# A fused layer: query projection and gate/up matmuls in separate stages, attention scores evacuated by VectorE

## The diff under test

There are three parts. Query stage: the interleaving is gone; the query units run by themselves, with two PSUM buffers for the unit and separate ones for sums and rotation, and the gate/up units of the first half run afterwards in the same code as those of the second half. Some tiles of the rotary embedding are float32 in place of bfloat16, also in the key stage. Attention: VectorE copies each score chunk from PSUM to a float32 tile of four pairs in SBUF (with the mask added where there is one), and ScalarE takes the exponential from there. The copy of the row sums and of the broadcast reciprocal moves from ScalarE to VectorE, and the normalisation of a head is done after the work of the next head.

```diff
@@ query stage
-                    t1 = sb("p2_t1", [128, 1024], BF16)
+                    t1 = sb("p2_t1", [128, 1024], F32)
+                    t2 = sb("p2_t2", [128, 1024], F32)
-                    qps = SP.enter_context(nc.psum_tensor("p2_qps", [128, 1024], F32))
-                    post_ps = SP.enter_context(nc.psum_tensor("p2_post", [128, 1024], F32))
-                    gps = SP.enter_context(nc.psum_tensor("p2_gps", [128, 1024], F32))
-                    ups = SP.enter_context(nc.psum_tensor("p2_ups", [128, 1024], F32))
+                    qps = SP.enter_context(nc.psum_tensor("p2_qps", [128, 2 * 1024], F32))
+                    sums_ps = SP.enter_context(nc.psum_tensor("p2_sums", [4, 1024], F32))
+                    rot_ps = SP.enter_context(nc.psum_tensor("p2_rot", [128, 1024], F32))
...
                             tensor.wait_ge(cH.h, u + 1)
-                            tensor.wait_ge(cE.h, u + 1)
...
                             tensor.wait_ge(cN1.h, u + 1)
-                            tensor.wait_ge(cF.h, u + 1)
...
-                            for ev, idx in events:
-                                if ev == "p2":
...
-                                    if u >= 1:
-                                        _post(tensor, u - 1)
...
-                                else:
-                                    ic = idx
...
+                            for u, (h, hh) in enumerate(qunits):
+                                tensor.wait_ge(cWp[h % 2].h, 16 * (h // 2 + 1))
+                                if u >= 2:
+                                    tensor.wait_ge(cH.h, u - 1)
...
+                                mm.then_inc(cM.h, 1)
+                                cM.inc()
+                                if u >= 1:
+                                    _post(tensor, u - 1)
                             _post(tensor, len(qunits) - 1)
@@ feed-forward stage
-                        if hh == 1:
-                          with ExitStack() as SS:
+                        with ExitStack() as SS:
@@ attention, TensorE
                                     if pr >= 2 and ich % 2 == 0:
-                                        tensor.wait_ge(eEx.h, base_eEx + pr - 1)
+                                        tensor.wait_ge(eEv.h, base_eEv + pr - 1)
...
-                                    if j == 2 and h >= 1:
-                                        tensor.wait_ge(eSm.h, base_eSm + h)
-                                        mm = tensor.matmul(
-                                            rb_ps[:, 0:512], onesr[:, :],
...
                                         if jj == 0 and h >= 1:
-                                            tensor.wait_ge(eSm.h, base_eSm + h)
+                                            tensor.wait_ge(eSv.h, base_eSv + h)
...
                                 mm2.then_inc(eAV.h, 1)
                                 eAV.inc()
+                                if h >= 1:
+                                    bcast(tensor, h - 1)
+                            bcast(tensor, NH - 1)
@@ attention, VectorE
+                            def sums_evac(vector, hb):
+                                vector.wait_ge(eAV.h, base_eAV + hb + 1)
+                                vector.tensor_copy(
+                                    sums_sb[0:1, (hb % 2) * 512:(hb % 2) * 512 + 512],
+                                    sm_ps[0:1, 0:512]).then_inc(eSv.h, 1)
+                                eSv.inc()
+
+                            def tail(vector, hb):
+                                vector.wait_ge(eB2.h, base_eB2 + hb + 1)
+                                vector.tensor_copy(
+                                    rb_sb[:, (hb % 2) * 512:(hb % 2) * 512 + 512],
+                                    rb_ps[:, 0:512])
+                                vector.drain()
+                                vector.tensor_tensor(
+                                    ogs[:, hb * 512:(hb + 1) * 512],
+                                    o_ps[:, (hb % 2) * 512:(hb % 2) * 512 + 512],
+                                    rb_sb[:, (hb % 2) * 512:(hb % 2) * 512 + 512],
+                                    ALU.mult).then_inc(eNo.h, 1)
+                                eNo.inc()
+
                             for h in range(NH):
+                                if h >= 1:
+                                    sums_evac(vector, h - 1)
                                 for j in range(nch):
+                                    pr = ich // 2
+                                    if pr >= 4 and ich % 2 == 0:
+                                        vector.wait_ge(eEx.h, base_eEx + pr - 3)
+                                    vector.wait_ge(eC.h, base_eC + ich + 1)
+                                    po = (pr % 2) * 1024 + (ich % 2) * 512
+                                    so = (pr % 4) * 1024 + (ich % 2) * 512
                                     if j >= 4 * g:
+                                        op = vector.tensor_tensor(
+                                            scr[:, so:so + 512], sc_ps[:, po:po + 512],
+                                            masks[:, k * 512:(k + 1) * 512], ALU.add)
+                                    else:
+                                        op = vector.tensor_copy(
+                                            scr[:, so:so + 512], sc_ps[:, po:po + 512])
...
+                                if h >= 1:
+                                    tail(vector, h - 1)
@@ attention, ScalarE
-                                    scalar.activation(
-                                        ptb[:, j0 * 512:(j0 + 2) * 512],
-                                        sc_ps[:, po:po + 1024], AF.Exp,
...
-                                scalar.copy(sums_sb[0:1, so:so + 512], sm_ps[0:1, 0:512])
...
-                                scalar.copy(rb_sb[:, so:so + 512], rb_ps[:, 0:512]
-                                            ).then_inc(eBE.h, 1)
+                                    scalar.wait_ge(eEv.h, base_eEv + pr + 1)
+                                    scalar.activation(
+                                        ptb[:, j0 * 512:(j0 + 2) * 512],
+                                        scr[:, (pr % 4) * 1024:(pr % 4) * 1024 + 1024],
+                                        AF.Exp,
...
+                                if h >= 1:
+                                    recip_chain(scalar, h - 1)
+                            recip_chain(scalar, NH - 1)
```

More of the change, by code:

```diff
@@ L592, in build_program @@
                     cSp = [sem("cSpa"), sem("cSpb")]
[L593 to L607, removed]
                     with nc.Block("p2") as block:
+                        qunits = [(h, hh) for h in range(NH) for hh in range(2)]
                         @block.sync
@@ L630, in _ @@
                         def _(gpsimd):
-                            for hh0 in range(2):
+                            for h in range(NH):
+                                if h >= 2:
+                                    gpsimd.wait_ge(cM.h, 2 * (h - 1))
                                 gpsimd.dma_start(
-                                    out=wbuf[:, hh0 * E:hh0 * E + E],
-                                    in_=_ap(wq_h, hh0 * E * 128,
+                                    out=wbuf[:, (h % 2) * E:(h % 2) * E + E],
+                                    in_=_ap(wq_h, h * E * 128,
@@ L669, in _post @@
+                                ).then_inc(cWp[h % 2].h, 16)
+                                cWp[h % 2].inc(16)
                         def _post(tensor, u):
@@ L709, in _ @@
                         def _(tensor):
[L710 to L713, removed]
-                                    if u >= 1:
-                                        _post(tensor, u - 1)
[L716 to L722, removed]
-                                            mm = tensor.matmul(
[L724 to L730, removed]
-                                    ic = idx
-                                    tensor.wait_ge(aWp[ic % 2].h, 32 * (ic // 2 + 1))
-                                    if ic >= 1:
-                                        tensor.wait_ge(aSi.h, ic)
-                                    gw_ = gwb[:, (ic % 2) * E:(ic % 2) * E + E]
-                                    for ec in range(NEC):
-                                        for q4 in range(2):
-                                            tensor.matmul(
-                                                gps[:, q4 * 512:(q4 + 1) * 512],
-                                                gw_[:, ec * 128:(ec + 1) * 128],
-                                                xn_cols(ec, FHH * 1024 + q4 * 512, 512),
-                                                start=(ec == 0), stop=(ec == NEC - 1))
-                                    if ic >= 1:
-                                        tensor.wait_ge(aH.h, ic)
-                                    uw_ = uwb[:, (ic % 2) * E:(ic % 2) * E + E]
-                                    for ec in range(NEC):
```

(184 more changed lines are left out.)

114 lines of the change are left out of this document (25 added, 89 removed).

## The computation

```python
xn = layernorm(x)
q = rope(rms_norm(xn @ Wq.T, q_norm_w))   # 16 heads of 128
k = rope(rms_norm(xn @ Wk.T, k_norm_w))   # 4 key/value heads
v = xn @ Wv.T
# low-rank bias of rank 32 for 12 heads; 4 of them made symmetric
bias = (Rq @ Rk^T [+ its transpose, halved]) * graph_scale
attn = softmax(causal(q @ k^T / sqrt(128) + bias))
s = (attn @ v) @ Wo.T
h = silu((xn @ gate_w.T) * gate_s) * ((xn @ up_w.T) * up_s)   # 5632 wide
g = silu((h @ down_w.T) * down_s)
y = x + s * g
```

## Where the time went without the edit

| what | us |
|---|---|
| median of two timed runs | 5541.24 (5389.88 to 5692.6) |
| the profiled execution's own time | 5352.95 |
| its span, slowest core | 5351.0 |
| TensorE busy | 4211.3 (79%) |
| ScalarE busy | 1017.1 (19%) |
| VectorE busy | 778.4 (15%) |
| spans of the 8 cores | 5309.9 to 5351.0 |

### Profiler output for the unedited kernel

One profiled execution on the slowest core, in us unless ns is written; L12 is line 12 of the kernel. 1 busy time (PEld: TensorE's weight loads), 2 busy tenths in 40 slices (PEclk: granted clock), 3 DMA queues, 4 the chain that ended last, 5 costly groups with the idle time before them and its releaser, 6 DMA issues. The chain is left out here.

```text
span 5351.0 us, 38137 instructions; the slowest of 8 cores (5309.9 to 5351.0 us)
## 1 busy us (share of the span) xinstructions
PE 4211.3 (79%) x15274; PEld 1512.0 (28%) x15274; DVE 778.4 (15%) x888; ACT 1017.1 (19%) x1052; POOL 315.9 (6%) x311
## 2 busy tenths in 40 slices
PE   2667577777777777989999988577979979997884
PEld 1222222322222223434444433111111111111333
DVE  7032111111111110000000000021111110011005
ACT  2111111111111110000000000133333332334112
POOL 0000000000000000001111100000000000000000
PEclk9978788888888888999999999655565565557995
DMA  3211644433334333448778544400000000000448
GB/s 127 36 12 16 114 46 47 43 43 40 42 39 45 42 42 57 75 75 79 74 76 79 63 76 78 116 11 23 7 22 4 5 22 3 4 3 27 78 68 274
DMA packets 546941, 285.71 MB, mean 53 GB/s; under 512 B 456787, under 2 KB 528468, under 8 KB 540244
## 3 DMA queue, kind: packets, MB, share of 16 engines
q0 software_dynamic: 498480, 162.55, 28.0%
q1 hardware_dynamic: 48292, 120.72, 6.8%
HBM read 395.44 MB, written 50.33 MB: 83 GB/s over the span
## 5 line engine op out<-in xcount | busy, mean ns | idle before, releaser
L970 PE MATMUL p_dps<-p_hfm,p_dwb 128*128 128x512 bf16 x2816 | 626.5, 386 | 83.4 <-ACT p_gout L988 60.7
L1293 ACT ACTIVATE p_ptb<-p_sc,st_bnegb 128x1024 bf16<-128x1024 f32 x320 | 351.9, 1115 | 644.0 <-DVE p_sc L1265 338.8
L970 PEld LDWEIGHTS p_dps<-p_hfm,p_dwb 128*128 128x128 bf16 x2816 | 278.3, 99 | 432.0 <-issue 114.5
L1185 PE MATMUL p_sc<-p_qg,p_kfm 128*128 128x512 bf16 x640 | 342.6, 544 | 51.4 <-DMA p_qg<-sp_q 51.4
L738 PE MATMUL p_gps<-xn_fm,p_gwb 128*128 128x512 bf16 x1408 | 315.2, 382 | 33.1 <-ACT p_sg L814 32.3
L1224 PE MATMUL p_o<-p_ptb,p_vsb 128*128 128x512 bf16 x448 | 255.2, 570 | 102.5 <-ACT p_ptb L1293 102.5
L898 PE MATMUL p_gps<-xn_fm,p_gwb 128*128 128x512 bf16 x1408 | 312.4, 380 | 21.9 <-DMA p_uwb<-wu 21.9
L723 PE MATMUL p_qps<-xn_fm,p_wbuf 128*128 128x512 bf16 x1024 | 288.7, 452 | 38.1 <-DMA p_wbuf<-wq 38.1
L905 PE MATMUL p_ups<-xn_fm,p_uwb 128*128 128x512 bf16 x1408 | 311.1, 379 | 0.0
L748 PE MATMUL p_ups<-xn_fm,p_uwb 128*128 128x512 bf16 x1408 | 311.1, 379 | 0.0
L1265 DVE TENSOR_TENSOR p_sc<-p_sc,p_masks 128x512 f32<-128x512 f32 x256 | 174.3, 697 | 755.8 <-PE p_sc L1192 373.3
(11 more groups left out here) (152 smaller groups left out, 2925.2 us busy)
## 6 DMA issues: line engine op xcount, KB each, us to landing
p_gwb<-wg POOLq DMA_DIRECT2D x88, 512.0 KB, 6.6
p_uwb<-wu POOLq DMA_DIRECT2D x88, 512.0 KB, 8.4
p_dwb<-wd POOLq DMA_DIRECT2D x88, 512.0 KB, 5.9
p_xt<-x SPq DMA_DIRECT2D x32, 1024.0 KB, 8.0
y<-p_outb SPq DMA_DIRECT2D x16, 1024.0 KB, 11.6
p_wbuf<-wq POOLq DMA_DIRECT2D x16, 512.0 KB, 11.1
sp_q<-p_qout SPq DMA_DIRECT2D x64, 128.0 KB, 1.8
sp_g<-p_gout SPq DMA_DIRECT2D x32, 256.0 KB, 2.0
```

What stands on the lines that cost most here:

```text
L970: mm = tensor.matmul(dps[:, oc4 * 1024 + q4 * 512: oc4 * 1024 + (q4 + 1) * 512], wv_[:, oc4 * 128:(oc4 + 1) * 128], hfm[:, ic * 1024 + q4 ...
L1185: last = tensor.matmul(sc_ps[:, po:po + 512], kfm[:, kv * S + j * 128: kv * S + (j + 1) * 128], qg[:, h * 512:(h + 1) * 512], start=True, ...
L1293: scalar.activation(ptb[:, j0 * 512:(j0 + 2) * 512], sc_ps[:, po:po + 1024], AF.Exp, bias=bneg_b[:, col:col + 1]).then_inc(eEx.h, 1)
```

## Expected

The prediction took TensorE to set the time in both changed places. From 5390 us it subtracted 219 us for the query chain, with attention and moved gate/up matmuls at zero, giving 5170 us, range 5040 to 5390 us.

## On the chip

The edit saved 3.1% of the run time.

The changed kernel took 5233.31 us (median of 11 runs), the kernel before in the same comparison 5370.11 us (median of 10). The ratio is 0.9692, 95% interval 0.963 to 0.9755: faster by 3.1%, some 165 us. Its mean granted clock was 0.790 before and 0.796 after, with spans of 5351.0 and 5149.3 us, a difference of 201.7 us.

The account below looks back on a forecast made before the run.

Parts of the forecast that it names:

- The chain of small matmuls: Query stage: small matmuls ending each of 32 units fall from 16.3 to 9.5 us a unit, saving 219 us.
- Its two causes: Query stage: the old chain holds activation table switches around the interleaved Silu and a wait for the whole rotary sum.
- The gate and up matmuls are only moved ... and their Silu never was in the way.: Feed-forward first half: gate and up matmuls cost alone on TensorE what they cost interleaved, so no change.
- I put the sum at zero.: Attention: at most 102.5 us of exponential waits removed, 105 us of new stops added; net change taken as zero.
- The strongest way to the other side: Attention: exposed evacuation at 320 chunk pairs, 224 us, plus 105 us stops; grows 329 us, kernel 5500 us.
- The start of the sum: Whole kernel: the faster unprofiled time before the change, 5390 us, from which the saving was subtracted.

## Afterwards

### Why the prediction was right

The main cause: the query units, taken out of the interleaving, no longer have two waits in the chain of small matmuls that follows each unit: one for two switches of ScalarE's activation tables (the wait before the broadcast fell from 163.0 to 79.7 us), one for the whole rotary sum (93.4 to 0.2 us). Queries and the first gate/up half took 1224.9 us in place of 1483.2 us, 258.3 us less. Attention gave 76.2 us of it back. With the old attention put back into the changed kernel it took 5090.24 us, a ratio to the kernel before of 0.954 in place of 0.969.

**The chain of small matmuls, forecast as 219 us saved.** The forecast took the cost of a unit's chain from the key stage of the same kernel, which already had the form of the new query stage: 9.5 us a unit against 16.3 us. Measured for the three matmul groups after: (78.6 + 79.7 + 32.4 + 84.7 + 32.3 + 0.2) / 32 = 9.6 us, where each group is busy plus idle time. That is 213.8 us less than the 521.7 us before. A stage of the same form in the same trace was a nearly exact price.

**Its two causes, both shown.** Silu ran on ScalarE between the norm of one unit and that of the next, and cost two switches of activation tables a unit, one load ahead of Silu and one ahead of the next norm's Ln; none stands between Ln and Exp. With Square for Silu in the kernel before, and nothing else changed, the stage was 128.4 us shorter on core 3: 85.7 us of idle time, close to the 79.5 us of 62 loads of 1.283 us, and 42.7 us of busy time, since the granted clock rose from 0.82 to 0.85. (On core 0, whose clock was 0.81 in that run, it was 79.2 us shorter; that this equals the loads is chance, 89.6 us less idle and 10.4 us more busy time.) In the timeline Silu ended at 729.86 + 1.11 = 730.97 us, the load ran from 730.99 for 1.28 us, and Ln began at 732.29 us. The Trainium skill, in "ScalarE: Activation LUTs", section "What ACT_TABLE_LOAD costs", gives a drain with every load, about 2.66 us together. The timeline has no room for one, and the measurement decides: 1.28 us a switch. The other cause is the wait for the whole rotary sum before the second norm: with that one wait put back into the changed kernel the query stage grew by 130.5 us. In the kernel before the wait was 93.4 us, with faster bfloat16 operations on VectorE behind it.

**The step that was too small: "The gate and up matmuls are only moved ... and their Silu never was in the way."** It was: the gate matmuls waited 32.3 us for it before, 12 times, and never after. TensorE's busy time in these stages also fell, from 1094.8 to 420.2 + 610.9 = 1031.1 us, with the same matmuls: the float32 broadcast from 112.8 to 78.6 us, the query matmuls from 288.7 to 263.9 us. The gate and the query matmuls before, and the query matmuls after:

```profile
L738 PE MATMUL p_gps<-xn_fm,p_gwb 128*128 128x512 bf16 x1408 | 315.2, 382 | 33.1 <-ACT p_sg L814 32.3 <-DMA p_uwb<-wu 0.9
L723 PE MATMUL p_qps<-xn_fm,p_wbuf 128*128 128x512 bf16 x1024 | 288.7, 452 | 38.1 <-DMA p_wbuf<-wq 38.1
...
L670 PE MATMUL p_qps<-xn_fm,p_wbuf 128*128 128x512 bf16 x1024 | 263.9, 423 | 38.9 <-DMA p_wbuf<-wq 38.9
```

The granted clock went from 0.82 in the mixed stage to 0.77 in the queries and 0.99 in the gate/up part, whose 620.4 us are about half the time. So 258.3 us is 194.6 us of idle time and 63.7 us of busy time. The forecast priced the chain, the busy time of its broadcast included, and left out the wait for Silu and what the clock gave the query matmuls. Most of the 63.7 us seems to come from the shorter waits: without the table switches alone 42.7 us of busy time went (core 3), and the rotary wait put back cost 10.1 us. What the separation itself adds was not tried.

**The step that failed in attention: "I put the sum at zero."** This was the forecast for attention: a stop at the head of each head's scores costs 105 us, and the waits for the exponential, at most 102.5 us, go. The stop came out near, 102.6 us, but by luck in part: the forecast had 62 stops of 1.7 us, and the trace has 56 of 1.83 us, as the first two heads of each of the four groups do not wait. It is there because the scaled output of the last head but one is ready only after the broadcast at the end of the head before. The wait for the exponential gave back 67 us and not up to 102.5 us, and all idle time together rose by just 16.9 us (226.2 to 243.0 us). The missing part is that the same matmuls took 59.4 us longer (1306.4 to 1365.8 us busy) at a clock of 0.56 in place of 0.58. The forecast put the clock into the upper part of the range and at nothing in the sum, as a state of the stage and not as something that the order of work changes. That the order does change it was shown by moving that one wait behind the first scores: hardly any idle time went (17 us), and the stage was 102.4 us shorter, at 0.60.

**The strongest way to the other side**, the copy of each score chunk standing in the open at every pair (224 us), did not come: TensorE's score matmuls never waited for a copy, and the output matmuls waited 35.4 + 9.9 us for the exponential in the whole stage, 108.8 us before. The copies (384 of 690 ns) and masked copies (256 of 691 ns) fit behind the matmuls.

Forecast 5170 us, measured 5233.31 us. The two errors, 39 us too little saved in the queries and 76 us too little lost in attention, partly cancel; some 18 us from the start and the last stages, which the forecast left out, hide more. The start of the sum hides the rest: 5390 us is the faster of two timed executions, and the kernel before took about 5350 us in most of the later ones. The saving forecast was 219 us, the one measured 201.7 us on core 0 and some 165 us in the timed comparison, where the slowest core counts: cores 2 and 3, for example, had the query stage at 624 to 627 us and a clock of 0.74 in the profiled execution.

### What to carry to other kernels

Before interleaving two stages, list what the second one puts between the links of the first one's dependent chain: here a Silu cost 1.28 us for each of two table switches per unit, and sharing one PSUM tile cost a wait for the rotary sum of 2.9 us per unit. The idle time is not the whole price: without the switches the clock of the stage rose too, and half as much again was gained in busy time. Price a changed stage from a stage of the same form in the same trace, if there is one. And place a wait as late as its buffer allows, not at the head of the loop; judge it by the stage's length and the granted clock, because the idle time alone showed 17 us of the 102 us that moving it was worth.

### What the runs showed of the hardware that was not expected

In attention TensorE's clock did not follow how busy it was; it differed with the kind of matmuls that ran. Heads 0 to 3 of each group have two 32-row bias matmuls per chunk, heads 4 to 11 one, and heads 12 to 15 none. All rows are the windows view of core 0 of the kernel before. The first is a stretch within head 0 of the last group, the second its heads 0 to 3; then come its heads 4 to 11 and 12 to 15, and last the same three stretches of the group before it.

```profile
4400.00:4424.00 24.00, 24.00 (x49) 3.87 (x48) 0.00 (x0) 6.10 (x6) 0.00 (x0) 0.50 0.00 0
4395.00:4559.00 164.00, 161.73 (x326) 26.91 (x326) 13.27 (x19) 43.59 (x45) 0.00 (x0) 0.52 0.01 3
```

```profile
4554.00:4842.00 288.00, 278.17 (x530) 51.75 (x528) 27.91 (x40) 89.00 (x96) 0.00 (x0) 0.52 0.01 4
4842.00:4925.00 83.00, 68.08 (x200) 15.04 (x199) 13.37 (x20) 43.50 (x48) 0.00 (x0) 0.87 0.02 7
```

```profile
3964.80:4088.00 123.20, 120.85 (x246) 20.40 (x246) 13.27 (x19) 34.68 (x37) 0.00 (x0) 0.53 0.01 4
4088.00:4305.60 217.60, 207.58 (x402) 39.22 (x401) 27.92 (x40) 71.17 (x80) 0.00 (x0) 0.54 0.02 5
4305.60:4395.00 89.40, 58.16 (x156) 12.51 (x155) 14.65 (x21) 38.01 (x44) 0.00 (x0) 0.77 0.10 31
```

Busy 24.00 of 24.00 us, the engine was held at 0.50 of full speed, 1.2 GHz. With 32-row matmuls in every chunk it had 0.52 to 0.54, busy 95 to 99% of the time. Without them it had 0.87, busy 82%, most of the time at 2.4 GHz, and 0.77, busy 65%. In the second group the three stretches had 0.54, 0.56 and 0.73. In the first and shortest group they had 0.57, 0.55 and 0.58, which does not show the difference. Part of the difference in busy time follows from the clock itself, since the same matmul lasts longer at the lower one (the score matmul 586 ns on average in heads 0 to 3 of the last group, 430 ns in heads 12 to 15), so the busy share alone says nothing of the cause. The Trainium skill, in "TensorE: Matmul & The Clock Gate", section "What's actually happening", says that the throttled state is the default and that activity releases it. The feed-forward part of this trace agrees (0.99 when busy 98%, 623.40 of 633.00 us); the rows above do not, if activity is read as busy time. That the 32-row matmuls are what held the clock down is the reading that these rows suggest; a run without them in the first heads was not made. They do not fix the clock by themselves: in heads 0 to 3 of the last group the same matmuls ran at 0.50 in the changed kernel and at 0.59 with the one wait moved behind the first scores, 24 us shorter. These are the two rows, in this order:

```profile
4177.00:4353.00 176.00, 169.78 (x326) 27.67 (x327) 50.47 (x74) 41.45 (x39) 0.00 (x0) 0.50 0.01 2
4101.50:4253.50 152.00, 149.78 (x327) 26.73 (x327) 48.62 (x71) 41.45 (x39) 0.00 (x0) 0.59 0.01 2
```

Why moving a wait of two microseconds raised the clock of the stage from 0.56 to 0.60 stays open too. The stop (56 waits, 102.6 us) and the wait for the exponential (37 waits, 35.4 us, the longest 2.3 us) had become one kind of wait (73, 125.0 us, the longest 4.0 us), much as in the kernel before (71, 102.5 us, the longest 3.9 us, a clock of 0.58); whether their number, their length or their place matters was not separated.
